# A decoder layer's first three passes: other load queues, other places for the weight work

**Trace summary.** One profiled execution on the slowest core, in us unless ns is written; L12 is line 12 of the kernel. 1 busy time (PEld: TensorE's weight loads), 2 busy tenths in 40 slices (PEclk: granted clock), 3 DMA queues, 4 the chain that ended last, 5 costly groups with the idle time before them and its releaser, 6 DMA issues.

```text
span 1312.6 us, 32089 instructions
## 1 busy us (share of the span) xinstructions
PE 1227.9 (94%) x10775; PEld 1026.8 (78%) x10807; DVE 1041.2 (79%) x2582; ACT 691.1 (53%) x1579; POOL 797.0 (61%) x1434
## 2 busy tenths in 40 slices
PE   3579999999999999999999999999999999999965
PEld 3467788888888888888888888888888888888743
DVE  3666788888888888888888888888888888888555
ACT  1345555455665555556655455665555556555432
POOL 2445567766666676666667765666676666657541
PEclk9689999999999999999999999999999999999987
DMA  7400000000000000000000000000000000000000
GB/s 232 143 10 12 14 14 17 17 12 12 12 16 16 12 16 16 8 12 16 16 12 16 16 16 8 12 16 16 12 16 16 12 8 16 12 13 13 6 4 8
DMA packets 30373, 28.62 MB, mean 22 GB/s; under 512 B 7680, under 2 KB 28672, under 8 KB 30080
## 3 DMA queue, kind: packets, MB, share of 16 engines
q1 hardware_dynamic: 27984, 24.99, 6.2%
q10 hardware_dynamic: 2352, 3.15, 0.7%
HBM read 23.93 MB, written 4.19 MB: 21 GB/s over the span
## 4 chain that ended last, share of the span: by engine, by line
PE 88%; DVE 4%; POOL 3%; issue 2%; ACT 2%; DMA 1%; SPq 0%; POOLq 0%; DVEq 0%; ACTq 0%
PE bank L1270 17%; PE bank L1360 16%; PE bank L1352 5%; PE bank L1330 5%; PE bank L1193 4%; PE bank L1202 4%; PE bank L1243 4%; PE bank L1165 3%; PE bank L1233 2%; PE bank L1385 2%; PE bank L1283 2%; PE bank L1182 2%; PE bank L1380 2%; PE bank L1166 2%; PE bank L1167 2%; PE bank L1340 2%
## 5 line engine op out<-in xcount | busy, mean ns | idle before, releaser
L1270 PE MATMUL bank<-xcT,wq 128*128 128x128 f32 x2048 | 237.9, 277 | 2.5 <-ACT xcT L620 2.5
L1270 PEld LDWEIGHTS bank<-xcT,wq 128*128 128x128 f32 x2048 | 232.7, 193 | 7.3 <-issue 3.1
L1360 PE MATMUL bank<-wo,oT 128*128 128x256 f32 x1024 | 231.4, 379 | 0.0
L1360 PEld LDWEIGHTS bank<-wo,oT 128*128 128x128 f32 x1024 | 189.9, 190 | 23.5
L830 DVE SCALAR_TENSOR_TENSOR xc<-bank,cw,xc 128x124 f32<-128x124 f32 (+2 forms) x576 | 163.9, 340 | 9.2 <-ACT xc L590 2.0
L635 ACT ACTIVATE qT<-bank,bqT 128x128 f32<-128x128 f32 x384 | 109.5, 368 | 51.5 <-PE bank L1270 51.2
L358 POOL TENSOR_SCALAR m_mv<-m_mv 128x1 f32<-128x1 f32 x32 | 6.9, 215 | 157.2 <-DVE m_mv L798 157.1
L426 POOL TENSOR_TENSOR rq<-rq,minus_half 128x16 f32<-128x16 f32 x32 | 93.1, 2909 | 7.8 <-DVE rq L928 7.8
L984 DVE SCALAR_TENSOR_TENSOR h<-h,bank 128x512 f32<-128x512 f32 x64 | 44.0, 688 | 63.4 <-ACT h L674 63.4
L438 POOL TENSOR_TENSOR pr<-pr,mask 128x512 f32<-128x512 f32 x64 | 83.0, 1316 | 15.0 <-DVE pr L935 15.0
L448 POOL TENSOR_TENSOR pr<-pr,mx 128x512 f32<-128x512 f32 x64 | 65.5, 1043 | 40.8 <-DVE mx L947 40.8
(11 more groups left out here) (221 smaller groups left out, 3047.8 us busy)
## 6 DMA issues: line engine op xcount, KB each, us to landing
x_in<-in_x SPq DMA_DIRECT2D x32, 128.0 KB, 2.0
c_in<-in_ctx SPq DMA_DIRECT2D x32, 128.0 KB, 2.0
x_m<-in_x SPq DMA_DIRECT2D x32, 128.0 KB, 2.0
out<-x SPq DMA_DIRECT2D x32, 128.0 KB, 1.7
wq<-in_L_xattn_Wq SPq DMA_DIRECT2D x1, 2048.0 KB, 9.4
wo<-in_L_xattn_Wo SPq DMA_DIRECT2D x1, 2048.0 KB, 12.3
w_in<-in_L_attn_W_in SPq DMA_DIRECT2D x1, 1288.0 KB, 8.5
qT<-in_L_ffn_w_gate ACTq DMA_DIRECT2D x1, 1024.0 KB, 9.2
```

The source lines that it names most:

```text
L1270: last = mm(x_Qbank[g][:, (n % 4) * P:(n % 4 + 1) * P], wq[:, c, n * HD:(n + 1) * HD], xcT[:, c, :], start=(c == 0), stop=(c == DC - 1))
L1360: last = mm(X1[:, 0:D], oT[:, n, :, :], wo[:, n, :], start=(n == 0), stop=(n == NH - 1))
```

**Timings so far.**

- median of 3 runs: 1319.17 us (1315.02 to 1319.58)
- the profiled execution: 1314.49 us, span 1312.6 us
- TensorE (PE) busy: 1227.9 us, 94%
- VectorE (DVE) busy: 1041.2 us, 79%
- GpSimd (POOL) busy: 797.0 us, 61%
- ScalarE (ACT) busy: 691.1 us, 53%
- TensorE busy in the first three of 40 slices: 3, 5 and 7 tenths, later 9
- mean TensorE clock over the span: 0.979 of full

**Computes.**

```python
def weight_quant(w):
    s = 1.0 / clip(mean(abs(w)), 1e-5)
    return clip(round(w * s), -1, 1) / s

def reference(x, ctx, mask, ...):
    # mixer: z, xBC, dt = LN(x) @ W_in ; dt = softplus(dt + dt_bias) ; A = -exp(A_log)
    #        xBC = silu(conv4(xBC) + conv_b) ; y = ssd(x * dt, A * dt, B, C) + x * D_param
    #        y = rms(y * silu(z)) * norm_w @ W_out
    x = x + mixer(LN(x))
    # attention: q = rms(h @ Wq + bq) * qn_w ; k = rms(ctx @ Wk + bk) * kn_w ; v = ctx @ Wv + bv
    x = x + softmax(q @ k.T / sqrt(128) + mask) @ v @ Wo
    # feed-forward: h = silu(q8(x) @ q(w_gate).T) * (q8(x) @ q(w_up).T) ; q8(rms(h) * ln_weight) @ q(w_down).T
    return x + ffn(LN(x))
```

**Modification.** Loads: the small vectors of the mixer (conv_b, conv_w, dt_bias, A_log, D_param, norm_w) are issued by ScalarE, the large ones by SyncE, with W_in in two parts and the three feed-forward matrices behind the second tile of x. The semaphores of small loads are split, so that each use waits for less. w_down is staged in a buffer of its own, and query squares' buffer takes the absolute values.

Engines: the absolute sums move from VectorE to ScalarE (`w_sum`), one TensorE product makes all three means (`w_total`), and a rounding is two operations on VectorE and one on ScalarE instead of three on VectorE. They stand in other passes: rounding 0 in pass 0, 1 in pass 1, 2 in pass 2. GpSimd computes the first tile's deviation before it scales the taps, and scales W_out later. In passes -1 and 0 the decay's ratio stands ahead of the convolution of B and C. In pass 0 the output projection, residual and statistics of tile 0 stand ahead of the next tile's projection, and pass 1 begins with the turn of its attention input.

```diff
--- before.py
+++ after.py
@@ -178,8 +178,10 @@
...
-        w_stage = [qT[:].rearrange("p a h s -> p (a h s)"), q2[:].rearrange("p a h s -> p (a h s)"),
-                   oT[:].rearrange("p h a s -> p (h a s)")]
+        w_dn = sb("w_dn", [P, 2 * FF])
+        round_c = sb("round_c", [P, 1])
+        w_stage = [qT[:].rearrange("p a h s -> p (a h s)"), oT[:].rearrange("p h a s -> p (h a s)"), w_dn[:]]
+        w_abs = q2[:].rearrange("p a h s -> p (a h s)")
@@ -240,18 +242,9 @@
...
-            sp.dma_start(w_in[:], W_in.rearrange("(c p) n -> p c n", p=P)).then_inc(s["w_in_l"].sem, 16)
-            sp.dma_start(cw[:], conv_w.rearrange("(j p) w -> p j w", p=P)).then_inc(s["w_conv"].sem, 16)
-            sp.dma_start(a_neg[:], row(A_log, NHM)).then_inc(s["w_conv"].sem, 16)
-            sp.dma_start(dtb[:], row(dt_bias, NHM)).then_inc(s["w_conv"].sem, 16)
-            sp.dma_start(cb[:], conv_b.rearrange("(j p) -> p j", p=P), allow_slow_non_contiguous=True).then_inc(s["w_conv"].sem, 16)
-            for u in range(2):
-                sp.dma_start(d_ch[u * HP:(u + 1) * HP, :],
-                             D_param.rearrange("(j u) -> u j", u=2)[u:u + 1].to_broadcast([HP, XCH]),
-                             allow_slow_non_contiguous=True).then_inc(s["w_skip"].sem, 16)
-            sp.dma_start(nw[:], norm_w.rearrange("(j p) -> p j", p=P), allow_slow_non_contiguous=True).then_inc(s["w_skip"].sem, 16)
-            sp.dma_start(w_out[:], W_out.rearrange("(j p) n -> p j n", p=P)).then_inc(s["w_out_l"].sem, 16)
-            sp.dma_start(c_in[:], ctx_t[0]).then_inc(s["c_loaded"].sem, 16)
+            w_cols = W_in.rearrange("(c p) n -> p c n", p=P)
+            sp.dma_start(w_in[:, :, 2 * DI:], w_cols[:, :, 2 * DI:]).then_inc(s["w_bc_l"].sem, 16)
+            sp.dma_start(w_in[:, :, 0:2 * DI], w_cols[:, :, 0:2 * DI]).then_inc(s["w_in_l"].sem, 16)
@@ -293,13 +286,20 @@
...
+            for n, (w, cols) in enumerate(((w_gate, D), (w_up, D))):
+                sp.dma_start(w_stage[n].rearrange("p (j n) -> p j n", n=cols), w.rearrange("(j p) n -> p j n", p=P)
+                             ).then_inc((s["w_gate_l"], s["w_up_l"])[n].sem, 16)
+            sp.dma_start(w_out[:], W_out.rearrange("(j p) n -> p j n", p=P)).then_inc(s["w_out_l"].sem, 16)
+            sp.dma_start(w_stage[2].rearrange("p (j n) -> p j n", n=FF), w_down.rearrange("(j p) n -> p j n", p=P)
+                         ).then_inc(s["w_down_l"].sem, 16)
+            sp.dma_start(c_in[:], ctx_t[0]).then_inc(s["c_loaded"].sem, 16)
@@ -340,12 +340,8 @@
...
-            pool.wait_ge(s["w_conv"].sem, 16 * W_CONV)
-            g.tensor_scalar(cw[:], cw[:], 0.5, None, ALU.mult).then_inc(s["p_scaled"].sem, 1)
-            g.tensor_scalar(cb[:], cb[:], 0.5, None, ALU.mult).then_inc(s["p_scaled"].sem, 1)
-            pool.wait_ge(s["p_exp"].sem, 1)
-            g.tensor_scalar(a_neg[:], a_neg[:], -1.0, None, ALU.mult).then_inc(s["p_scaled"].sem, 1)
+            g.memset(round_c[:], -ROUND).then_inc(s["c_round"].sem, 1)
@@ -492,16 +490,31 @@
...
+                if first == 0:
+                    pool.wait_ge(s["w_out_l"].sem, 16)
+                    pool.wait_ge(s["w_skip"].sem, 16 * W_SKIP)
+                    g.tensor_tensor(w_out[:], w_out[:], bcast(nw[:, :].unsqueeze(2), [P, XCH, D]),
+                                    ALU.mult).then_inc(s["p_wout"].sem, 1)
                 if ms is not None:
                     m_norm(ms)
+                if first == -1:
+                    pool.wait_ge(s["p_exp"].sem, 1)
+                    g.tensor_scalar(a_neg[:], a_neg[:], -1.0, None, ALU.mult).then_inc(s["p_scaled"].sem, 1)
+                    pool.wait_ge(s["p_scaled"].sem, 3)
                 if m is not None:
                     m_rms(m)
+                if first == 0:
+                    x_norm(m)
@@ -511,26 +524,23 @@
...
+            pool.wait_ge(s["w_conv"].sem, 16 * W_CONV)
+            g.tensor_scalar(cw[:], cw[:], 0.5, None, ALU.mult).then_inc(s["p_scaled"].sem, 1)
+            g.tensor_scalar(cb[:], cb[:], 0.5, None, ALU.mult).then_inc(s["p_scaled"].sem, 1)
+            body(*tiles(-1), first=-1)
+            body(*tiles(0), first=0)
+
...
-            for i in range(2, 5):
+            pool.wait_ge(s["w_small"].sem, 16 * W_SMALL)
+            body(*tiles(2), first=2)
@@ -543,9 +553,27 @@
...
+            act.dma_start(cb[:], conv_b.rearrange("(j p) -> p j", p=P), allow_slow_non_contiguous=True).then_inc(s["w_conv"].sem, 16)
+            act.dma_start(cw[:], conv_w.rearrange("(j p) w -> p j w", p=P)).then_inc(s["w_conv"].sem, 16)
+            act.dma_start(dtb[:], row(dt_bias, NHM)).then_inc(s["w_rate"].sem, 16)
+            act.dma_start(a_neg[:], row(A_log, NHM)).then_inc(s["w_rate"].sem, 16)
+            for u in range(2):
+                act.dma_start(d_ch[u * HP:(u + 1) * HP, :],
+                              D_param.rearrange("(j u) -> u j", u=2)[u:u + 1].to_broadcast([HP, XCH]),
+                              allow_slow_non_contiguous=True).then_inc(s["w_skip"].sem, 16)
+            act.dma_start(nw[:], norm_w.rearrange("(j p) -> p j", p=P), allow_slow_non_contiguous=True).then_inc(s["w_skip"].sem, 16)
+
+            def w_sum(n):
+                act.wait_ge((s["w_gate_l"], s["w_up_l"], s["w_down_l"])[n].sem, 16)
+                count(act, s["q_sum"], n)
+                sc.activation(w_abs, w_stage[n], ACT.Abs, accum_out=wsum[:, n:n + 1]).then_inc(s["q_sum"].sem, 1)
+
+            def w_ternary(n):
+                act.wait_ge(s["q_step"].sem, 2 * n + 2)
+                sc.activation(w_tern[n], w_stage[n], ACT.Identity, bias=round_c[:, 0:1]).then_inc(s["q_bf"].sem, 1)
@@ -683,13 +711,15 @@
...
                 if m is not None:
                     m_tap_x(m)
+                if first == 0:
+                    w_sum(1)
@@ -712,11 +742,19 @@
...
                 if mn is not None:
                     m_xnT_copy(mn)
+                if first == -1:
+                    act.wait_ge(s["w_rate"].sem, 16 * W_RATE)
+                    sc.activation(a_neg[:], a_neg[:], ACT.Exp).then_inc(s["p_exp"].sem, 1)
+                    act.wait_ge(s["p_scaled"].sem, 2)
+                if first == 0:
+                    w_sum(2)
                 if xb is not None:
...
+                if first == 1:
+                    w_turned(0)
@@ -728,45 +766,54 @@
...
+                if first == 0:
+                    w_ternary(0)
+                    act.wait_ge(s["w_kv"].sem, 32)
+                    sc.copy(wk_hi[:], wk).then_inc(s["p_hi"].sem, 1)
+                    sc.copy(wv_hi[:], wv).then_inc(s["p_hi"].sem, 1)
...
+                if first == 1:
+                    w_ternary(1)
+                if first == 2:
+                    w_ternary(2)
...
+                    if first in (-1, 0):
+                        m_dt_exp(mn)
                     m_tap_bc(mn)
-                    m_dt_exp(mn)
+                    if first not in (-1, 0):
+                        m_dt_exp(mn)
...
                     m_tanh_bc(mn)
                     m_tanh_z(mn)
+                if first == -1:
+                    w_sum(0)
+                if first == 2:
+                    w_turned(2)
@@ -1017,40 +1064,26 @@
...
-            def w_sum(n):
-                dve.wait_ge((s["w_gate_l"], s["w_up_l"], s["w_down_l"])[n].sem, 16)
...
-            def w_scale(n):
...
-                dve.wait_ge(s["q_step"].sem, 4 * n + 2)
-                v.tensor_scalar(w_stage[n], w_stage[n], winv[:, n:n + 1], 1.0, ALU.mult, ALU.min).then_inc(s["q_step"].sem, 1)
+            def w_means():
+                dve.wait_ge(s["q_tot"].sem, 1)
+                v.tensor_scalar(wmean[:], F0[:, 0:3], 1.0 / (D * FF), QUANT_EPS, ALU.mult, ALU.max).then_inc(s["q_mean"].sem, 1)
+                dve.wait_ge(s["q_mean"].sem, 1)
+                v.reciprocal(winv[:], wmean[:]).then_inc(s["q_mean"].sem, 1)
+                dve.wait_ge(s["q_mean"].sem, 2)
...
-                dve.wait_ge(s["q_step"].sem, 4 * n + 3)
-                v.tensor_scalar(w_stage[n], w_stage[n], -1.0, ROUND, ALU.max, ALU.add).then_inc(s["q_step"].sem, 1)
-                dve.wait_ge(s["q_step"].sem, 4 * n + 4)
-                if n == 2:
-                    dve.wait_ge(s["q_t"].sem, 2)
-                v.tensor_scalar(w_tern[n], w_stage[n], ROUND, None, ALU.subtract).then_inc(s["q_bf"].sem, 1)
+                v.tensor_scalar(w_stage[n], w_stage[n], winv[:, n:n + 1], ROUND, ALU.mult, ALU.add).then_inc(s["q_step"].sem, 1)
+                dve.wait_ge(s["q_step"].sem, 2 * n + 1)
+                v.tensor_scalar(w_stage[n], w_stage[n], ROUND - 1.0, ROUND + 1.0, ALU.max, ALU.min).then_inc(s["q_step"].sem, 1)
 
...
-                if first == 0:
-                    w_scale(0)
-                    w_round(0)
-                if first == 1:
-                    w_sum(2)
@@ -1067,9 +1100,6 @@
...
-                if first == -1:
-                    w_sum(0)
-                    dve.wait_ge(s["p_scaled"].sem, 3)
@@ -1078,19 +1108,20 @@
...
```

(155 more changed lines are left out.)

**Effect.** New time over old: 0.9849, so faster.

The changed kernel takes 1298.05 us (median of 4 executions, 1295.57 to 1300.45) against 1319.18 us before (1315.02 to 1319.58): a ratio of 0.9849, 95% interval 0.9824 to 0.9874. It is faster by 1.5%.

The account below looks back on a forecast made before the run. The first passes were taken as bound by latency, load waits and work queued ahead of the critical step, steady passes by TensorE. Gains of 19.5 us less 1.5 leave 18: 1319.2 becomes 1301 us, range 1292 to 1311.

Parts of the forecast that it names:

- only the filling changes: Whole kernel: the change acts only on the first hundred microseconds; nothing later than the fourth pass changes.
- The first pass, forecast at 8.5 us: First pass: small loads on ScalarE's queue and GpSimd's deviation first bring TensorE's first activations at about 12, not 20.64.
- The second pass, forecast at 4 us: Second pass: weight sum of 2.29 us leaves VectorE ahead of the gate; decay logarithm starts before the convolution: 4 us.
- this reordering: Second pass: output projection ahead of the next tile's gives some time back where the clock is low; no size given.
- The third pass, forecast at 3 us at the gate and 4 us at the end: Third pass: three w_down operations no longer hold the gate, 3 us; scores no longer wait for its evacuation, 4 us.
- the forecast sum: First three passes together: 19.5 us gained, before the fourth pass pays its part.
- The fourth pass, forecast to pay 1.5 us: Fourth pass: pays about 1.5 us for the work that moves into it.

**Why the prediction was right, and which of its steps were not.**

**The main cause.** The kernel became 1.5% faster because the filling of the pipeline got shorter: the fourth pass starts at 78.55 us, not 100.23. Two parts make it: the second tile of x is there at 13.52 us, not 22.76, and sums, roundings and turns of the weights no longer stand ahead of critical steps in the second and third pass. They are worth more together than apart. With the new loads alone the kernel of before took 1313.34 us, 5.0 us less than the 1318.32 of the kernel before beside it. With the moved work alone, on the old loads, it took 1309.33 us, 8.4 us below the 1317.76 us of the kernel before beside it. Both together took 1298.05, 21.1 us less than 1319.18. In the traces the sixth pass starts 3.0 us earlier with the loads, 9.1 with the work and 15.9 with both: 3.8 us exist only in common. The trace with the new loads alone shows where they stick: VectorE waits 6.42 us for w_gate, which it sums ahead of the second tile's statistics.

**Where it acts.** The forecast that only the filling changes held. The passes of the loop take 37.80 us in both traces, and from the sixth pass to the last scores the lead stays at 16 us.

**The first pass, forecast at 8.5 us: right in size, wrong in the wait that sets it.** The forecast took ScalarE to be held by issuing seven small loads until about 12 us. It was done at 5.28 us and wrote the first transpose at 8.79 us, 11.9 us earlier than before. This is not what set the pass: with the old loads put back the transpose came at the same 8.79, and the first convolution still started at 26.62, against 26.13 in the kernel before and 17.24 in the changed one. What set the pass was the second tile of x: issued at 6.77, there at 13.52, against 22.76 before, 9.2 us earlier. That this is near the forecast's 8.5 is luck. With the old loads SyncE, issuing the small ones, came to this tile only at 18.61.

In the changed kernel the load of this tile was not slow by its size or by the megabyte in front of it. Between 7.9 and 11.2 us the 16 DMA engines moved 323 packets of ScalarE's queue and 0.00 MB. These are the loads of D_param and norm_w, element by element; they landed 8.0 and 8.5 us after their issue, norm_w at about 13.2. Issued 5.5 us later, they let the same tile land 2.0 us after its issue, and the kernel took 1294.64 us. What exactly held the load while the engines were busy 4% of the time, the traces do not show. By the Trainium skill's page "DMA: Bandwidth & Descriptors", section "Rules for kernel authors", a last dimension that is not contiguous becomes one descriptor per element; the 323 packets without measurable bytes agree. The same page, section "Issuing engines are not separate DMA queues", says that loads started by different engines run on the same 16 DMA engines and interleave. With the old loads the trace agrees: in the same stretch ScalarE's queue moved 0.78 MB and SyncE's 0.33. In the changed kernel's 3.3 us it does not, as SyncE's queue moved nothing.

**The second pass, forecast at 4 us.** VectorE's first gate went from 46.02 to 36.00 us, 10.0 us, of which 9.2 came with the second tile. The query projection of the third pass (TensorE's product with Wq) starts at 53.07, not 65.84: 12.8 us earlier. So the pass brought 3.6 us beyond the tile, and with the old loads put back, where the tile was no earlier than before, these queries came at 61.43, 4.4 us earlier. The size was right. The reason was so in part: only 0.8 us had come by the gate, from which the weight sum of 2.29 us had gone, as the gate now waits 1.72 us for TensorE's product. The rest came behind the gate, where the output projection now stands ahead of the next tile's: the residual follows the start of the gate by 8.7 us, not 13.5. The forecast had expected this reordering to cost something. It was not tried alone.

**The third pass, forecast at 3 us at the gate and 4 us at the end.** The gate moved from 82.49 to 65.02 us, 17.5 us, and the queries ahead of it from 9.01 to 7.31 us at a higher clock, which the forecast did not have. To the start of the fourth pass the lead grew to 21.7 us, where the forecast sum was 19.5. But the reason given, that w_down's preparation leaves the pass, bears less than 7 us: put back into the third pass, one rounding behind the gate, it delayed the fourth pass by 4.9 us only, and the gate by 0.86 (65.02 to 65.88). So the 4 us at the end were right (4.0), and of the 3 at the gate moving the preparation bore 0.9; that run keeps the shorter roundings, two operations on VectorE for three, and what these bore was not tried.

**The fourth pass, forecast to pay 1.5 us: the step that failed.** It paid 5.6 (35.7 to 41.36 us). Read against the start of the pass, in the trace before and after: the queries start at 5.5 and 6.5, since GpSimd is still at the decay logarithm of the third pass when the statistics come; the product for the mixer begins at 17.1 and 18.9; the squares of the gate enter TensorE at 20.8 and 23.9, since two roundings of 1.25 us stand ahead of the gate; the output projection starts at 24.8 and 29.5, since the clock fell; and the turn of w_down adds 0.9. The clock: TensorE was busy 2.13 us from 100 to 104, and from 104 to 108 the granted clock was 0.57, so mostly the lower of its two levels, 1.2 GHz. With the roundings behind the gate it was busy 3.40 us, the clock stayed at 1.00 (2.4 GHz), and the pass took 38.49 us. With w_down back in the third pass it took 35.67 us, and the fifth pass started 0.8 us earlier than in the changed kernel. So moving w_down out of the third pass gave 4.9 us and cost 5.7: in the trace nothing is left of it. By the times it may still be worth something, 1298.05 against 1300.87 us, with ranges that overlap.

**The sum.** Forecast 19.5 less 1.5, 18 us and 1301; in the trace 21.7 less 5.6, 16 us; by the medians 21.1 us and 1298.05. Two errors in opposite directions, of 2 and 4 us, kept the forecast near, and that is luck too.

**What stays open.** The traces account for 16 of the 21 us. The emptying of the pipeline is not touched by the change, yet took 50.3 to 52.6 us in seven traces. It took 50.3 in the two (the kernel before, and the changed one with the old loads) that had a granted clock of 1.00 in the 15 us that begin some 13 us behind the last scores, and over 52 in the five that had 0.73 to 0.82 there. A gain made in the filling can be lost again: with the roundings behind the gate the sixth pass started 3.0 us earlier, but the trace lost 1.7 us of that just ahead of the last scores, at a clock of 0.91, and 0.3 behind them, and the median was 0.55 us lower. Of the executions of the changed kernel the two at a mean clock of 0.978 took 1300.34 and 1300.45 us, the two at 0.982 1295.76 and 1295.57; in the kernel before time and clock do not go together so simply (1314.75 at 0.977, 1316.97 at 0.983). Why the clock differs was not tried.

**What to carry to other kernels.**

While a software pipeline fills, what counts is the one load or operation that each engine has in front of its next critical step. Move an early load forward and take away the work ahead of its user together, since either alone can gain little (5.0 and 8.4 us here, 21.1 together). Work moved to a later pass is free only if it stands behind that pass's critical step, not ahead of it: two roundings of 1.25 us ahead of a gate cost 2.9 us of the pass, 1.3 as a wait and 1.6 by the clock; in the time this was not seen. Loads of single elements belong behind the loads that are waited for, also when they are on another queue.

**What the runs showed of the hardware.**

Small strided loads on one queue stopped a large load on another: 2 KB of D_param in two loads and 2 KB of norm_w, issued from 3.01 to 5.28 us by ScalarE, kept 128 KB issued by SyncE at 6.77 from landing until 13.5 us; from 7.9 to 11.2 us the DMA engines were busy 4% of the time. Issued from 8.64 us on, they left that load its usual 2 us.

The granted clock fell to 0.57 after 4 us in which TensorE still worked for 2.13 us, with no wait above 1.3 us among them, and did not fall where it worked for 3.40 us.
